# A graph kernel's row heads: a contiguous load spread by TensorE products in place of a gather of single elements

**Trace summary.** One profiled execution on the slowest core, in us unless ns is written; L12 is line 12 of the kernel. 1 busy time (PEld: TensorE's weight loads), 2 busy tenths in 40 slices (PEclk: granted clock), 3 DMA queues, 4 the chain that ended last, 5 costly groups with the idle time before them and its releaser, 6 DMA issues.

```text
span 1140.5 us, 24122 instructions
## 1 busy us (share of the span) xinstructions
PE 1053.5 (92%) x9822; PEld 726.2 (64%) x9822; DVE 691.0 (61%) x1203; ACT 602.8 (53%) x1356; POOL 393.3 (34%) x213
## 2 busy tenths in 40 slices
PE   4797899994799999999999999999999999999994
PEld 2696899993666666666666665555555555555552
DVE  3243776662999999999999997122333333333323
ACT  3999100671789888898899887112111111122111
POOL 2565100163397366596668063000100000000000
PEclk9897999997599999999999999999999999999997
DMA  9975778961056666666555530056666666666600
GB/s 269 317 250 179 226 264 286 346 250 48 13 195 215 207 207 207 207 205 205 185 177 187 170 112 27 4 198 212 232 222 222 222 222 222 222 222 222 222 25 16
DMA packets 208245, 217.80 MB, mean 191 GB/s; under 512 B 6590, under 2 KB 184242, under 8 KB 207995
## 3 DMA queue, kind: packets, MB, share of 16 engines
q1 hardware_dynamic: 194671, 200.94, 53.4%
q0 software_dynamic: 4928, 10.26, 2.9%
q10 hardware_dynamic: 8524, 4.94, 1.4%
HBM read 140.56 MB, written 75.55 MB: 189 GB/s over the span
## 4 chain that ended last, share of the span: by engine, by line
PE 68%; DVE 3%; ACT 3%; issue 1%; POOL 0%; POOLq 0%
PE dense_p L1523 44%; PE win_p L1515 11%; PE win_p L1609 4%; PE win_p L1585 2%; PE win_p L1600 2%; PE win_p L1617 2%; DVE st L1379 2%; ACT uv L1415 1%; PE lin_p L1578 1%; DVE adj_all L1379 1%; PE lin_p L1540 1%; ACT adj_all L1479 1%; PE code_p L1503 1%; ACT total L1419 1%; PE win_p L1624 1%
## 5 line engine op out<-in xcount | busy, mean ns | idle before, releaser
L1479 ACT CAST adj_all<-win_p 128x392 f16<-128x392 f32 x784 | 346.3, 497 | 44.4 <-PE win_p L1515 20.9
L1523 PE MATMUL dense_p<-adj_all,g_all 128*128 128x448 f16 x1372 | 363.2, 351 | 0.2 <-ACT adj_all L1479 0.2
L1515 PEld LDWEIGHTS win_p<-adj_all,st 128*128 128x128 f16 x3136 | 215.2, 101 | 135.6 <-DVE adj_all L1379 21.5
L1523 PE MATMUL dense_p<-adj_all,total 128*128 128x448 f16 x1372 | 275.1, 353 | 0.0
L1515 PE MATMUL win_p<-adj_all,st 128*128 128x98 f16 x3136 | 256.6, 213 | 15.6 <-DVE adj_all L1379 10.3
L1379 DVE TENSOR_TENSOR st<-iota_lo,code 128x2048 f16<-128x2048 f16 x196 | 241.5, 1232 | 6.6 <-ACT code L1400 6.6
L738 PE MATMUL agg_p<-ahot,arows 128*64 128x64 f32 x3240 | 212.9, 231 | 22.5 <-issue 19.4
L738 PEld LDWEIGHTS agg_p<-ahot,arows 128*64 128x64 f32 x3240 | 206.9, 146 | 29.3 <-issue 28.9
L1523 PEld LDWEIGHTS dense_p<-adj_all,total 128*128 128x128 f16 x1372 | 133.0, 98 | 135.3 <-issue 26.6
L1379 DVE TENSOR_TENSOR adj_all<-iota_mv,code 128x1568 f16<-128x1568 f16 x196 | 191.9, 979 | 0.0
L1202 POOL DMA_DIRECT2D out_dram<-xt x14 | 10.4, 743 | 334.9 <-DVE xt L1343 334.9
(11 more groups left out here) (185 smaller groups left out, 705.5 us busy)
## 6 DMA issues: line engine op xcount, KB each, us to landing
adj_d<-adj_all SPq DMA_DIRECT2D x12, 5488.0 KB, 18.8
adj_all<-adj_d SPq DMA_DIRECT2D x12, 5488.0 KB, 18.9
arows<-in_edge_attr_dram SPq DMA_DIRECT2D x45, 960.0 KB
arows<-in_edge_attr_dram SPq DMA_DIRECT2D x9, 640.0 KB
ql<-h_d SPq DMA_DIRECT2D x14, 224.0 KB, 3.1
h<-in_x_dram SPq DMA_DIRECT2D x4, 768.0 KB
xt<-in_x_dram SPq DMA_DIRECT2D x13, 224.0 KB, 2.7
out_dram<-xt POOLq DMA_DIRECT2D x13, 224.0 KB, 2.8
```

Source lines behind the costliest of these rows:

```text
L1479: nc.scalar.copy(adj[:, b % 2, :, j * GN + k * WN:j * GN + (k + 1) * WN], win_p[:, n % 4, 0:WP * MV].rearrange("p (h d) -> p h d", d=WN)). ...
L1515: ins = nc.tensor.matmul(win_p[:, n % 4, 0:WP * MV] .rearrange("p (h c t) -> p h c t", c=WP, t=PN)[:, :, c, :], st[:, i % 2, k // UW, pair ...
L1523: ins = nc.tensor.matmul(dense_p[:, half, 0:BN], g[:, c, s, :], adj[:, half, c, :], start=(c == 0 and s == 0), stop=(c == HI - 1 and s == 1))
```

**Old kernel.**

| | before |
|---|---|
| median of 3 runs | 1148.35 us (1132.28 to 1155.52) |
| the profiled execution: time, span | 1142.33 us, 1140.5 us |
| TensorE busy | 1053.5 us (92%) |
| VectorE busy | 691.0 us (61%) |
| ScalarE busy | 602.8 us (53%) |
| GpSimd busy | 393.3 us (34%) |
| moved by DMA | 217.80 MB, mean 191 GB/s |
| granted clock of TensorE, mean | 0.961 |

**Task.**

```python
h = jnp.maximum(_layernorm(x), 0.0)
# _L0_gnn_ref: deg counts the edges of each destination
deg = jax.ops.segment_sum(jnp.ones_like(dst, dtype=x.dtype), dst, num_segments=N)
dis = jax.lax.rsqrt(jnp.maximum(deg, 1.0))
norm = dis[src] * dis[dst]
# twice, with W1, b1 and W2, b2:
h = jax.nn.relu(jax.ops.segment_sum((h @ W)[src] * norm[:, None], dst, num_segments=N) + b)
...
# _L1_gnn_ref
agg = jax.ops.segment_sum(edge_attr, dst, num_segments=6250)      # 206250 x 64
h = jnp.concatenate([x, agg, u[batch]], axis=1)
h = leaky_relu(leaky_relu(h @ w1 + b1) @ w2 + b2) @ w3 + b3
```

**Modification.** The rows of 150 edges are loaded whole, 11 to a partition on 125 partitions, by one contiguous DMA on the SyncE queue, ahead of the attributes. VectorE takes the first element of each row into `heads` (125 x 11). Eleven products, each of a column of `heads` broadcast along the free axis with the identity, put the heads on all partitions, in three banks of their own (`heads_p`), which the small products share later. The conversion to 16 bit (`heads_b`) is split in two copies and stands between the first and the second hot tile. The sums no longer wait for it. The maximum that sets the number of rounds is taken at unit 2 from a copied column (`last_q`), its transposes stand after unit 1. `W1` and `b1` are loaded on the SyncE queue, behind the nodes.

```diff
@@ -77,6 +77,9 @@
 SB = 7
 SR = 150
 NSR = E // SR
+HK = 11
+HQ = NSR // HK
+assert HQ * HK == NSR and HQ <= P and 4 * HQ <= 512 and HK <= 12
 FAR = 1e6
 CLIP = 1000
 SC1 = 4096.0
...
@@ -199,8 +202,8 @@
 
         with ExitStack() as pre:
             adst = sb("adst", [AH, 2, AE], I32, pre)
-            heads_i = sb("heads_i", [1, NSR], I32, pre)
-            heads = sb("heads", [1, NSR], F32, pre)
+            dst_h = sb("dst_h", [HQ, HK * SR], I32, pre)
+            heads = sb("heads", [HQ, HK], F32, pre)
         with ExitStack() as pre:
             src_i = sb("src_i", [P, EC + 1], I32, pre)
             dst_i = sb("dst_i", [P, EC + 1], I32, pre)
...
@@ -260,15 +262,16 @@
             base_i = sb("base_i", [1, AT], I32, ph)
             at_i = sb("at_i", [1, TURNS], I32, ph)
             base_q = sb("base_q", [AH, 2], F32, ph)
+            last_q = sb("last_q", [AH, 2], F32, ph)
 
             tp = ps("tp1", [P, 2, 512], ph)
             agg_p = ps("agg_p", [P, AS, 512], ph)
-            heads_p = agg_p[:, :, :].rearrange("p b n -> p (b n)")
-            small_p = ps("small_p", [P, 2, 512], ph)
+            heads_p = ps("heads_p", [P, 3, 512], ph)
+            small_p = heads_p[:, 0:2, :]
             next_p = small_p[:, 0, 0:HI]
             mx_p = small_p[0:1, 0, 64:64 + HI]
-            norm_p = ps("norm_p", [P, 1], ph)
-            last_p = small_p[0:1, 0, 256:256 + AT]
+            norm_p = heads_p[:, 2, 0:1]
+            last_p = tp[0:1, 0, 0:AT]
             firstT_p, nextT_p, disT_p = (small_p[0:HI, 1, k * P:(k + 1) * P] for k in range(3))
             start_p = small_p[0:TP, 1, 3 * P:3 * P + FETCHES]
 
...
@@ -347,12 +351,14 @@
                     sp.dma_start(adst[0:1, 0, :], dst[0:AE].rearrange("(q e) -> q e", q=1)).then_inc(s_adst, 16)
                     sp.dma_start(adst[AH - 1:AH, 1, :], dst[E - AE:E].rearrange("(q e) -> q e", q=1)).then_inc(s_adst, 16)
 
+                sp.dma_start(dst_h[:, :], dst.rearrange("(q e) -> q e", q=HQ)).then_inc(s_heads, 16)
+
                 def load_nodes_part(a, b):
                     sp.dma_start(h[:, a:b, :], x[a * P:b * P, :].rearrange("(c p) f -> p c f", p=P)).then_inc(s_x, 16)
 
                 def load_edges():
                     sp.wait_ge(s_arel, 2)
-                    sp.wait_ge(s_heads_p, -(-NSR // 512))
+                    sp.wait_ge(s_heads_p, HK)
                     for to, of in ((dst_i, dst), (src_i, src)):
                         sp.dma_start(to[:, 0:EC], of[0:P * EC].rearrange("(p c) -> p c", p=P)).then_inc(s_edges, 16)
                         with nc.allow_non_contiguous_dma(reason="the last edges, one per partition"):
...
@@ -380,6 +386,9 @@
                             load_nodes_part(b * 12, b * 12 + 12)
                         sp.wait_ge(s_pad, 1)
                         sp.dma_start(h[0:TAIL, HI - 1, :], x[(HI - 1) * P:N, :]).then_inc(s_x, 16)
+                        sp.dma_start(W1_sb[:, :], W1).then_inc(s_w, 16)
+                        with nc.allow_non_contiguous_dma(reason="a bias, one element per partition"):
+                            sp.dma_start(b1_sb[:, :], b1.rearrange("(p a) -> p a", a=1)).then_inc(s_w, 16)
                     elif n == AU + 2:
                         load_edges()
                     elif n == AU + 10:
...
@@ -494,24 +502,22 @@
                 for t in range(2):
                     nc.vector.tensor_scalar(arel[:, t, :], adst[:, t, :], base_q[:, t:t + 1], None, ALU.subtract
                                             ).then_inc(s_arel, 1)
+                dve.wait_ge(s_arel, 2)
+                nc.vector.tensor_copy(last_q[:, :], arel[:, :, AE - 1]).then_inc(s_last, 1)
                 dve.wait_ge(s_heads, 16)
-                nc.vector.tensor_copy(heads[:, :], heads_i[:, :]).then_inc(s_heads_f, 1)
+                nc.vector.tensor_copy(heads[:, :], dst_h[:, 0:HK * SR:SR]).then_inc(s_heads_f, 1)
                 dve.wait_ge(s_targets, 3)
                 nc.vector.tensor_scalar(tgt[:, :], tgt[:, :], -0.5, None, ALU.add).then_inc(s_heads_b, 1)
-                dve.wait_ge(s_small_p, 2)
-                dve.wait_ge(s_const, 4)
-                ch.link(nc.vector.tensor_reduce(mx[:, 1:2], last_p[:, :], AX.X, ALU.max))
-                ch.link(nc.vector.tensor_scalar(cap[:, :], cap[:, :], mx[:, 1:2], None, ALU.is_le,
-                                                ALU.add, accum_out=rnd[:, :]))
-                nc.vector.tensor_copy(rounds_i[:, 1:2], rnd[:, :]).then_inc(s_rounds, 1)
                 dve.wait_ge(s_akept, len(AFILL))
                 ch.link(nc.vector.memset(relT[0:OVER // AC, 1, :], FAR))
                 ch.link(nc.vector.memset(hot[:, :, AQ * AC * AW:HOT], 0.0))
                 dve.wait_ge(s_base, 32)
                 make_hot(0, 0, 0)
+                dve.wait_ge(s_heads_p, HK)
+                nc.vector.tensor_copy(heads_b[:, 0:8 * HQ].rearrange("p (b n) -> p b n", b=2), heads_p[:, 0:2, 0:4 * HQ]
+                                      ).then_inc(s_heads_b, 1)
+                nc.vector.tensor_copy(heads_b[:, 8 * HQ:NSR], heads_p[:, 2, 0:NSR - 8 * HQ]).then_inc(s_heads_b, 1)
                 make_hot(0, 0, 1)
-                dve.wait_ge(s_heads_p, -(-NSR // 512))
-                nc.vector.tensor_copy(heads_b[:, :], heads_p[:, 0:NSR]).then_inc(s_heads_b, 1)
                 dve.wait_ge(s_const, 5)
 
                 for n in range(UNITS_A):
...
@@ -519,6 +525,13 @@
                         make_hot(0, (n + 2) // AU, (n + 2) % AU)
                     add_unit(0, n // AU, n % AU)
                     m = n - 2 * AU
+                    if n == 2:
+                        dve.wait_ge(s_small_p, 2)
+                        dve.wait_ge(s_const, 4)
+                        ch.link(nc.vector.tensor_reduce(mx[:, 1:2], last_p[:, :], AX.X, ALU.max))
+                        ch.link(nc.vector.tensor_scalar(cap[:, :], cap[:, :], mx[:, 1:2], None, ALU.is_le,
+                                                        ALU.add, accum_out=rnd[:, :]))
+                        nc.vector.tensor_copy(rounds_i[:, 1:2], rnd[:, :]).then_inc(s_rounds, 1)
                     if m < 0:
                         continue
                     if m == 0:
...
@@ -656,20 +669,15 @@
                                              ).then_inc(s_recounted, 1)
 
                 with nc.allow_non_contiguous_dma(reason="one element of each row or tile, once"):
-                    act.dma_start(heads_i[:, :], dst.rearrange("(a r c) -> a r c", a=1, c=SR)[:, :, 0]
-                                  ).then_inc(s_heads, 16)
                     act.dma_start(base_i[:, 1:AT], dst[AE - OVER:E].rearrange("(a t e) -> a t e", a=1, e=AE)[:, :, 0]
                                   ).then_inc(s_base, 16)
                     act.dma_start(base_i[:, 0:1], dst[0:1].rearrange("(a e) -> a e", a=1)).then_inc(s_base, 16)
-                act.dma_start(W1_sb[:, :], W1).then_inc(s_w, 16)
-                with nc.allow_non_contiguous_dma(reason="a bias, one element per partition"):
-                    act.dma_start(b1_sb[:, :], b1.rearrange("(p a) -> p a", a=1)).then_inc(s_w, 16)
                 for f, (t, c, n) in enumerate(AFILL):
                     act.wait_ge(s_aturned, f + 1)
                     nc.scalar.copy(relT[:, t:AT:2, c:c + n].rearrange("p q c -> p c q"),
                                    tp[:, f % 2, 0:n * AH].rearrange("p (c q) -> p c q", q=AH)
                                    ).then_inc(s_akept, 1)
-                act.wait_ge(s_heads_b, 2)
+                act.wait_ge(s_heads_b, 3)
                 for b in range(HI // SB):
                     count_rows(b)
                     if b >= 2:
...
@@ -749,20 +757,23 @@
                                                   arel[:, t, :].rearrange("q (p c) -> q c p", c=AC)[:, c + k, :],
                                                   ident[0:AH, 0:AH])
                     ins.then_inc(s_aturned, 1)
-                for t in range(2):
-                    nc.tensor.transpose(last_p[:, t * AH:(t + 1) * AH], arel[:, t, AE - 1:AE], ident[0:AH, 0:AH]
-                                        ).then_inc(s_small_p, 1)
 
                 pe.wait_ge(s_heads_f, 1)
-                for a in range(0, NSR, 512):
-                    part = slice(a, min(a + 512, NSR))
-                    nc.tensor.matmul(heads_p[:, part], ones[:, :], heads[:, part], start=True, stop=True
-                                     ).then_inc(s_heads_p, 1)
-                pe.wait_ge(s_heads_b, 2)
+                for k in range(HK):
+                    nc.tensor.matmul(heads_p[:, k // 4, k % 4 * HQ:(k % 4 + 1) * HQ],
+                                     heads[:, k:k + 1].to_broadcast([HQ, P]), ident[0:HQ, 0:HQ],
+                                     start=True, stop=True).then_inc(s_heads_p, 1)
                 for n in range(UNITS_A):
                     sum_unit(0, n // AU, n % AU)
                     m = n - 2 * AU
+                    if n == 1:
+                        pe.wait_ge(s_last, 1)
```

(10 more changed lines are left out.)

**Effect.** New time over old: 1.0101, so slower.

| | before | after |
|---|---|---|
| median | 1135.86 us (20 runs, 1121.44 to 1158.93) | 1149.35 us (20 runs, 1134.76 to 1162.11) |
| ratio to before | | 1.0101, 95% interval 1.0056 to 1.0146 |
| the profiled execution: time, span | 1142.33 us, 1140.5 us | 1135.52 us, 1133.7 us |
| TensorE busy | 1053.5 us | 1047.2 us |
| packets under 512 B, MB moved | 6590, 217.80 | 5209, 218.64 |

The change made the kernel about 1 per cent slower. The three runs known before the prediction had a median of 1148.35 us; with 20 runs the kernel before stands at 1135.86 us. The ratios leave out the runs that lie over 1.5 per cent above a kernel's fastest; the medians are over all runs.

The account below looks back on a forecast made before the run. It took TensorE, busy 139.52 of 144 us from 120 us, to carry an earlier start to the end. Wait removed 4, earlier arrival 4, load charged 1: 7 us earlier, 1148.35 - 7 = 1141 us, between 1125 and 1153.

Parts of the forecast that it names:

- The sign: Whole kernel: the change was forecast to make it faster, 1148.35 - 7 = 1141 us.
- The change takes that wait away: 4.0 us.: Start: TensorE's sums would begin when the first hot tile ends, 20.9 us, not 24.95 us after waiting for the heads.
- I count 4 us of earlier arrival: Start: with most small elements gone from the thin DMA stretch of about 6 us, the destinations reach VectorE 4 us earlier.
- 825 KB, about 2 us at 404 GB/s, of which I charge 1 us.: Start: the added contiguous load, behind the destinations and ahead of the attributes, would cost 1 us of its 2 us.
- the 7 us: Start: the total by which the sums were to begin earlier, subtracted whole from the kernel's time.
- A unit that starts earlier ends earlier: Sums: with TensorE busy 139.52 of 144 us from 120 us, the 7 us gained at the start reach the next stage.
- the head start: The sums' earlier beginning, 7 us, claimed to last until the next stage, which follows the last unit.
- I expect the holes to move with it, neither grow nor shrink.: Sums, 38 to 120 us: TensorE's idle stretches, busy 62.35 of 82 us, would shift with the earlier start, size unchanged.
- The sentence on the other side: Rival: earlier sums and load collide with node loads and gathers; one more hole, about 6 us, attributes 2 us later: 1155 us.

**Why the prediction was right or wrong.**

It forecast 1141 us, 7 us less than 1148.35. The measured 1149.35 us lies inside its range of 1125 to 1153, but by luck: three runs had put the kernel before 12.5 us too high, and over 20 runs it stood at 1135.86 us. The sign was wrong: the change costs 1.0 per cent (ratio 1.0101, 1.0056 to 1.0146).

The main cause is the new contiguous load of 825 KB ahead of the attributes. Added to the kernel before with nobody reading it, it alone gave a ratio of 1.0145 (1.006 to 1.023). The load with its products in place of the single elements, all else as before, gave 1.0141 (1.001 to 1.0273). Single elements put back in place of the load in the changed kernel gave 1.0039 twice: with the old products (0.9968 to 1.011) and with the new ones (0.9972 to 1.0105). None of the 34 runs with the load was under 1133.85 us, and 32 of the 89 without it were. So the cost goes with the load, though a small cost of the rest is not excluded.

Point by point:

- **"The change takes that wait away: 4.0 us."** It did not. The heads were no longer awaited in their 16 bit form, but engines work in order: VectorE had the copy of the heads ahead of the first hot tile, TensorE had the 5.01 us of products ahead of the sums. The diff showed both. Sums began at 23.39 us, 1.56 us earlier than before, and in another execution of the same start the kernel before began them at 22.82 us.
- **"I count 4 us of earlier arrival" of the destinations.** Right in mechanism: they came 5.4 us earlier, at 7.12 us in place of 12.51, and the first copy of them ended 3.6 us earlier, at 9.07 us in place of 12.68. But VectorE then waited 7.23 us for the new load, which ate it.
- **"825 KB, about 2 us at 404 GB/s, of which I charge 1 us."** This is the term that was mis-sized, and it carries the outcome. The load was not used before 18.22 us, 16 us after its issue, and it slowed all that moved beside it. From 8 to 16 us the changed kernel moved 235 GB/s; with the heads as single elements on 125 partitions in place of the load it moved 393 GB/s, with the DMA engines as busy. As an estimate from these two figures, 8 us at 158 GB/s less is 3.2 us of the full stream, in this stretch alone. The load's 125 packets of 6,600 bytes took 461 ns each (median in the trace), 14 bytes a ns; the attributes' packets of 2,560 bytes took 169 ns beside them until 20 us, and 102 ns, 25 bytes a ns, after that. The last node packet began at 41.2 us; in the kernel before it was 37.6, and with the single elements on 125 partitions 32.6 us. And with the products placed behind the first unit, the sums waited 6.76 us for attributes, until 20.89 us: the 7 us were not to be had at that place of the load.
- **"A unit that starts earlier ends earlier", so the head start is kept.** The traces do not bear it out. Sums that began at 21.56 us (single elements and their products back, the rest as changed) ended at 262.6 us, and sums that began at 29.03 us (the spare load added to the kernel before) ended at 250.8 us. A gain of 2.5 us by itself can't be seen in the times: with the products behind the first unit the sums began that much earlier, and the ratio to the kernel before was 1.0149, with an interval of 1 per cent to either side.
- **"I expect the holes to move with it, neither grow nor shrink."** The holes are the stretches between 38 and 120 us in which TensorE stalls. This had no row behind it. They hang on the indirect gathers of rows: with plain loads of the same bytes none was left, and the changed kernel took 1115.34 us. A hole costs 5 to 7 us, as much as all that the change was to gain, and the traces of the seven kernels with gathers have from three to seven batches with one. The sentence on the other side, 1155 us by one more hole, had the sign and took it for the less likely case. Its mechanism was not seen: six holes before, five after.

By what path the load costs 11 to 16 us is only partly shown. It slows the DMA stream of the first 17 us, but in the traces the first stage was not longer for it: to the first product of the second stage it lasted 265.5 to 272.5 us in the four kernels with the load and the gathers, and 266.2 to 278.1 us in the three without the load. What did make traces longer is a GpSimd copy of 15.5 us in the second stage, which cost about 9 us and stands in four of six traces with the load and in one of four without. Whether the load makes it more frequent is open. With the indirect gathers gone, the kernels without and with the load took 1109.7 and 1108.68 us, so that part of the cost may need those gathers; the intervals leave room for most of 1 per cent. Each trace is a single execution, and the three kernels with gathers and without the load were traced at 1138.88 to 1142.67 us: none of their 32 runs under 1133.85 us has a trace. What those have and the load takes away was not seen.

**What to carry to other kernels.**

A wait taken out of the code frees nothing while the awaited work stands ahead in the same engine's order: read both queues, instruction by instruction, before counting the gain. A contiguous load that fetches 150 times the bytes that are used is to be priced by its place in a full DMA stream, by the time from issue to use and by what the stream beside it loses, and not by bytes over bandwidth. Where single events of 5 to 9 us can come and go, fix the kernel's distribution with many runs before explaining a difference of 1 per cent, and do not expect one trace to show it.

**What the runs showed of the hardware.**

- During indirect gathers issued by GpSimd, TensorE can fall to one product in about 0.72 us, inside a chain that waits for nothing, until about 1 us after the batch's last gather instruction: 5.6 us from 50.7 us in the trace after. The clock fell to its lower level, 1.2 GHz, at 54.0 us, for 6.8 us. With plain loads of the same bytes from the same queue it did not happen in three traces. Three batches of the two main traces had no stall, and they took about 12 us in place of about 9 (96.8 to 108.4 us after). What couples the two is open.
- A GpSimd copy of 112x8 took 15.69 us where it took 0.19 us in the kernel before, with VectorE at work on two SBUF tensors. The Trainium skill, "SBUF — State Buffer", section "Who interferes with whom", says that such a VectorE instruction contends with a GpSimd instruction that reads SBUF. The trace agrees, with 15.5 us of delay.
- A contiguous load of 6,600 bytes to each of 125 partitions held the whole DMA stream at 235 GB/s from 8 to 16 us, where it ran at 393 GB/s without the load, the DMA engines busy in both.
- 1,375 single elements brought into one partition on the ScalarE queue kept the destinations on the SyncE queue back: they arrived at 12.51 us, and at 10.37 to 11.60 us in three other kernels, against 6.56 to 7.25 us in five kernels without the elements, and the stretch from 6 to 8 us moved 41 to 57 GB/s. The same 1,375 elements brought onto 125 partitions let them arrive at 8.08 us, at 248 GB/s.
- VectorE's first copy of the destinations, 0.17 us when it begins after 10 us, ended at 9.07 or 9.08 us in all six traces in which it began between 6.56 and 8.08 us, as GpSimd's last instruction of the start ended (9.06 us in the trace after). What holds it is open.
